# Splitting the softplus of a scan block over two schedule slots of ScalarE

## The edit

The eight passes stay in slot -9. The exponential and the logarithm go to slot -8, at the place where the call stands in ScalarE's order: behind that slot's gate-weight copy and `decay`, ahead of the drain of the embedding. The waits go with the piece that needs them.

```diff
-AT_DT_OUT = -9
+AT_SOFT = (-9, -9, -8, -8,)
...
-            def softplus(s, q):
-
-                act.wait_ge(dtin_landed, 16 * (s + 1))
-                act.wait_ge(S.drained, S.count("xb", s))
-                after(act, u_ready, s - 1)
-                after(act, dt_ready, s)
-                for dst, f in ((dt_[q % 2], ACT.Relu), (soft, ACT.Abs)):
+            def softplus(s, q, piece):
+
+                if piece == 0:
+                    act.wait_ge(dtin_landed, 16 * (s + 1))
+                    act.wait_ge(S.drained, S.count("xb", s))
+                    after(act, u_ready, s - 1)
+                if piece == 1:
+                    after(act, dt_ready, s)
+                if piece < 2:
+                    dst, f = ((dt_[q % 2], ACT.Relu), (soft, ACT.Abs))[piece]
                     for c in range(IC):
                         last = go(dst[:, c, :], dtin[:], f, scale=dtw[:, c:c + 1], bias=dtb[:, c:c + 1])
-                last.then_inc(soft_step, 1)
-                act.wait_ge(soft_step, 3 * s + 1)
-                go(soft[:], soft[:], ACT.Exp, scale=-1.0).then_inc(soft_step, 1)
-                act.wait_ge(soft_step, 3 * s + 2)
-                go(soft[:], soft[:], ACT.Ln, bias=1.0).then_inc(soft_step, 1)
+                    if piece == 1:
+                        last.then_inc(soft_step, 1)
+                if piece == 2:
+                    act.wait_ge(soft_step, 3 * s + 1)
+                    go(soft[:], soft[:], ACT.Exp, scale=-1.0).then_inc(soft_step, 1)
+                if piece == 3:
+                    act.wait_ge(soft_step, 3 * s + 2)
+                    go(soft[:], soft[:], ACT.Ln, bias=1.0).then_inc(soft_step, 1)
...
-                    for s, q in at(AT_DT_OUT):
-                        softplus(s, q)
+                    for piece in range(4):
+                        for s, q in at(AT_SOFT[piece]):
+                            softplus(s, q, piece)
```

## The computation

```python
xz = jnp.einsum('bld,ed->ble', x, in_proj_w)      # xb, z = halves of xz
...                                               # causal convolution of 4 taps
xb = jax.nn.silu(xc)
proj = jnp.einsum('bld,ed->ble', xb, x_proj_w)
dt_in = proj[..., :1]; Bp = proj[..., 1:1 + D_STATE]; Cp = proj[..., 1 + D_STATE:]
dt = jax.nn.softplus(dt_in * dt_w[:, 0] + dt_b)
dA = jnp.exp(dt[..., None] * A)
x_scaled = (xb * dt)[..., None] * Bp[..., None, :]
_, h = jax.lax.associative_scan(comb, (dA, x_scaled), axis=1)
y = jnp.einsum('bldn,bln->bld', h, Cp) + xb * D_param
```

## Where the time went without the edit

| what | value |
| --- | --- |
| median of 3 runs | 5629.7 us (5628.28 to 5631.26) |
| the profiled execution, its own time | 5629.32 us |
| its span in the profile | 5627.5 us |
| granted TensorE clock, mean | 0.909 |
| busy TensorE matmul / weight load | 4786.2 us (85%) / 4177.9 us (74%) |
| busy GpSimd | 4455.1 us (79%) |
| busy ScalarE | 3935.9 us (70%) |
| busy VectorE | 3742.6 us (67%) |
| chain that ended last | PE 33%; DVE 31%; ACT 23%; issue 9%; POOL 3% |

### Profiler output for the unedited kernel

One profiled execution on the slowest core, in us unless ns is written; L12 is line 12 of the kernel. 1 busy time (PEld: TensorE's weight loads), 2 busy tenths in 40 slices (PEclk: granted clock), 3 DMA queues, 4 the chain that ended last, 5 costly groups with the idle time before them and its releaser, 6 DMA issues.

```text
span 5627.5 us, 92000 instructions
## 1 busy us (share of the span) xinstructions
PE 4786.2 (85%) x31488; PEld 4177.9 (74%) x31488; DVE 3742.6 (67%) x7504; ACT 3935.9 (70%) x9282; POOL 4455.1 (79%) x3336
## 2 busy tenths in 40 slices
PE   4788888888888888888888888888888888888897
PEld 4677777777777777777777777777777777777776
DVE  3666666667667667667666666666676676676663
ACT  4777677677677777676676676776777776766752
POOL 5988878888788788788788788887887887887860
PEclk7899999999999989999999999999999999999987
DMA  4222222222222222222222222222222222222110
GB/s 108 57 46 60 66 54 59 66 54 57 68 49 60 68 51 60 59 61 60 53 66 60 54 59 67 54 57 68 50 60 69 49 60 65 54 60 54 56 38 24
DMA packets 730610, 328.77 MB, mean 58 GB/s; under 512 B 631543, under 2 KB 655393, under 8 KB 729889
## 3 DMA queue, kind: packets, MB, share of 16 engines
q1 hardware_dynamic: 730144, 322.89, 23.4%
HBM read 307.88 MB, written 14.90 MB: 57 GB/s over the span
## 4 chain that ended last, share of the span: by engine, by line
PE 33%; DVE 31%; ACT 23%; issue 9%; POOL 3%; SPq 1%; DVEq 0%; DMA 0%; ACTq 0%; POOLq 0%
DVE X L1063 13%; PE G L699 7%; PE SB L556 6%; ACT dA L867 5%; PE YB L579 4%; PE G L600 4%; DVE nmx L1110 3%; PE SB L658 3%; PE G L619 2%; PE G L671 2%; ACT dt L851 2%; ACT soft L851 2%; DVE hg L1179 2%; ACT y L882 2%; ACT pr L931 2%
## 5 line engine op out<-in xcount | busy, mean ns | idle before, releaser
L1063 DVE TENSOR_TENSOR_SCAN X<-dA,X 128x392 f32<-128x392 f32 x2048 | 1875.8, 958 | 1216.8 <-ACT dA L867 1181.7
L474 POOL TENSOR_TENSOR X<-X,Cb 128x784 f32<-128x784 f32 x1024 | 1893.4, 1849 | 4.6 <-DVE X L1063 4.6
L464 POOL TENSOR_TENSOR X<-u,Bb 128x784 f32<-128x784 f32 x1024 | 1894.9, 1850 | 2.1 <-DMA Bb<-proj_rows 2.1
L867 ACT ACTIVATE dA<-dt,negA 128x195 f32<-128x195 f32 x4096 | 1523.5, 418 | 287.4 <-DVE X L1063 249.1
L579 PE MATMUL YB<-idn,X 128*98 128x128 f32 x8192 | 1145.9, 288 | 29.0 <-POOL X L474 29.0
L579 PEld LDWEIGHTS YB<-idn,X 128*98 128x98 f32 x8192 | 974.9, 136 | 126.0 <-POOL X L474 105.3
L699 PE MATMUL G<-hg,we 128*128 128x196 f32 x4096 | 726.6, 334 | 79.0 <-DVE hg L1179 78.8
L699 PEld LDWEIGHTS G<-hg,we 128*128 128x128 f32 x4096 | 683.5, 192 | 89.9 <-issue 87.3
L556 PE MATMUL SB<-hT,win 128*128 128x196 f32 x2048 | 536.2, 435 | 183.2 <-ACT pT L946 164.6
L556 PEld LDWEIGHTS SB<-hT,win 128*128 128x128 f32 x2048 | 487.3, 259 | 213.2 <-ACT hT L808 191.4
L671 PE MATMUL G<-vs,pT 98*98 98x33 f32 x4096 | 419.4, 259 | 130.5 <-DVE att L1127 113.0
(11 more groups left out here) (147 smaller groups left out, 7284.5 us busy)
## 6 DMA issues: line engine op xcount, KB each, us to landing
Bb<-proj_rows SPq DMA_DIRECT2D x256, 392.0 KB, 4.5
Cb<-proj_rows SPq DMA_DIRECT2D x256, 392.0 KB, 3.8
Gb<-gate_rows SPq DMA_DIRECT2D x64, 784.0 KB, 4.6
px<-in_x SPq DMA_DIRECT2D x1024, 36.8 KB
out<-ob SPq DMA_DIRECT2D x64, 196.0 KB
dtin<-proj_rows SPq DMA_DIRECT2D x64, 98.0 KB, 2.8
we<-in_w_e SPq DMA_DIRECT2D x1, 2048.0 KB
proj_rows<-pj SPq DMA_DIRECT2D x64, 25.3 KB
```

Of the source, the lines that this page charges most:

```text
L464: tt(X[(GROUPS * s + g) % RING][:], u[q % 2][:, c:c + 1, :].broadcast_to([P, NG, T]), Bb[:, NG * ng:NG * (ng + 1), :], ALU.mult).then_inc( ...
L474: tt(t[:], t[:], Cb[:, n0:n0 + NG, :], ALU.mult).then_inc(prod_ready, 1)
L867: last = go(dA[i % DRING][:, j, 1:T], dt_[q % 2][:, c, 1:T], ACT.Exp, scale=negA[:, c, n:n + 1])
L1063: v.tensor_tensor_scan(t, dA[i % DRING].rearrange("p n t -> p (n t)"), t, 0.0, ALU.mult, ALU.add).then_inc(scan_done, 1)
```

## On the chip

Faster: a run takes 1.7% less time than it did.

The changed kernel takes 5529.16 us (median of 4 runs, 5522.53 to 5543.76) against 5630.02 us for the kernel before (4 runs, 5628.28 to 5631.26): a ratio of 0.9826, 95% interval 0.9812 to 0.9839. By the ratio that is 98 us less; the two medians lie 100.9 us apart. The profiled execution took 5522.53 us, the fastest of the four.

The account below looks back on a forecast made before the run. ScalarE was taken to bound the kernel around the change, with TensorE's input projection waiting on it. 62 periods times 1.28 us, 79 us off 5629.7, less little, gave 5551 us, range 5515 to 5590.

Parts of the forecast that it names:

- The next decay needs no load, and the return moves behind the drains: ScalarE: with copy and decay ahead of exponential and logarithm, that decay needs no table load; the return follows both drains.
- The load is worth 1.28 us an image, 79 us in all: ScalarE's path to the input projection: one table load of 1.28 us leaves it, 79 us over 62 periods.
- GpSimd gets the logarithm 1.8 us later and its slack absorbs that: GpSimd: waits 3.8 instead of 2.01 us for the logarithm; 3.0 us of idle before the output statistics absorb it.
- The later decay starts within 0.3 us of its old time: ScalarE, decay of the slot after, behind both drains: takes the return load yet starts within 0.3 us of before.
- The projection may partly escape the 0.5 clock: TensorE's input projection: partly leaving the 0.50 clock it runs at would give a few tens of us more.
- The clock as the way to slower: TensorE's output projection: 0.50 clock lasting through its 4.10 us loses about 2.3 us an image, 5772 us; slower 0.06.

## Looking back

### Why the prediction was right, and by how much it was off

The main cause of the gain (5630.0 to 5529.2 us, ratio 0.9826, 0.9812 to 0.9839): the return load of the exponential's activation table no longer stands on ScalarE's queue ahead of the two drains that the input projection waits for. With one tiny exponential behind the logarithm, which puts that load ahead of the two drains again and leaves the rest of the change as it is, the kernel took 5629.5 us. All of the gain depends on the place of that load. The load's move is not enough by itself: where in each image's period TensorE's clock drops decides how much of the time saved on ScalarE's queue shows in the end. The figures below by period are from the traces of the profiled executions, over the 49 periods in the middle of each, one period an image.

- *The next decay needs no load, and the return moves behind the drains.* Right. In the changed kernel the gate-weight copy, the decay and the exponential follow each other without a load, and 1.28 us of load stands behind the drain of the probabilities.
- *The load is worth 1.28 us an image, 79 us in all.* The right term, sized too small. The projection starts 9.64 us after the first softplus pass instead of 11.21: 1.57 us, and 62 x 1.57 is 97 us. The rest beyond the load of 1.28 us is lost overlap. From the copy's start to the decay's it took 1.62 us with the load between them and 0.22 without, so a load costs 1.40. Before, the exponential had to wait for the softplus passes to end, 3.68 us after their start; the copy that follows them now starts after 3.53, another 0.15.
- *GpSimd gets the logarithm 1.8 us later and its slack absorbs that.* Right in kind: it starts its sum 1.44 us later after the first pass and waits 3.39 us instead of 2.01, and 0.39 of its 4.29 us ahead of the output statistics is left in the period shown. The margin was smaller than the 1.2 us that the forecast implied, because the statistics came 2.45 us earlier and not 1.28.
- *The later decay starts within 0.3 us of its old time.* Right: 10.81 us after the first pass against 10.96.
- *The projection may partly escape the 0.5 clock.* It did: 4.3 us on average against 5.56. That gave little, because the bound moved. In 43 of the 49 periods of the changed kernel ScalarE reaches the first convolution tap, which reads the projection, without a wait: through the load, two decays and two drains, 14.64 us after the first pass. With the exponential and logarithm moved behind the drains the projection started 2.94 us earlier still, the tap stayed at 14.61 us, and the time fell by only 25 us, to 5504.2.
- *The clock as the way to slower.* The danger was real but in another place. The forecast put it at the output projection, which ran at 0.94 before. In the changed kernel the low level reaches at most 0.73 us into it, no further than before (0.79). It is TensorE's first 32 matmuls of the expert stage that catch it: 7.9 to 8.1 us instead of 5.54 in 10 of 49 periods, which then take 85.2 us, as long as before, and 5.9 to 7.0 us in another ten.

So the total came out near 62 times the path's share partly by luck. The six periods with the same time at the low level as before, and the same 5.56 us of projection, take 83.75 us instead of 85.32, 1.57 us less, which is the path alone. The others scatter from 82.17 to 85.48 us with the clock, and the mean of all, 83.43, happens to lie near that. With the logarithm alone moved, the projection started 1.45 us earlier than before, only 0.12 us later than in the full change, yet the kernel took 5623.2 us, because the expert products met the low clock in 46 of 49 periods. With nine matmuls added to TensorE's gaps ahead of those products, that kernel took 5470.1 and the full change 5465.7 us. And with 0.15 us more on ScalarE's queue ahead of the exponential, the changed kernel took 5597.2 us.

What stays open: what the change is worth with the clock held up throughout. No run kept it up in the kernel before, so how much of its 5630 us the added matmuls alone would take off, without the change, is not known. Nor is it shown why the low stretches lie at the same place in nearly every period before and wander after.

### What to carry to other kernels

A table load on an in-order activation queue costs what waits behind it: put the function from the other table last ahead of a gap, not ahead of a drain that another engine waits for, and, where a gap follows it, bring the old table back in the gap with a tiny activation. Here taking the softplus out of the tight stage, with two buffers for its input, returning the table early and moving one norm ahead on GpSimd gave 5321.6 us, and nine matmuls in TensorE's gaps 5265.4. When TensorE's clock moves between two levels inside a repeating schedule, a term of a tenth of a microsecond can be worth nothing or tens of microseconds; look at the spread of the periods in the trace, not only at their mean, before adding terms up.

### What the runs showed of the hardware that was not expected

- A table load took 1.28 us in every case (64 ahead of the logarithm, and 63 ahead of a decay before the change), and the queue lost 1.40 us with it. The Trainium skill's page "ScalarE: Activation LUTs", section "What ACT_TABLE_LOAD costs", gives about 1283 ns, which agrees, and adds a drain of about 1380 ns; no such drain shows in these traces, where the next activation starts 0.02 us after the load.
- The kernel before is insensitive at the point where the change acts: with 0.25 us more ahead of its projection it took 5633.2 us instead of 5629.5 (ratio 1.0007, 0.9998 to 1.0016), since a projection that starts later spends less of its time at the low clock. The changed kernel is oversensitive there: 0.15 us more made it 68 us slower.
- Idle time of TensorE ahead of a stage does not decide its clock alone. In the changed kernel 2.6 to 2.9 us of idle time stood ahead of the input projection in each of the 49 middle periods, and in 10 of them the projection still ran at the full clock (2.89 us). Ahead of the expert stage gaps of 2.20 and 1.01 us came before products that ran at 0.68 on average (8.09 us), and in the next period gaps of 2.20 and 1.26 us before products at 1.00 (5.54 us). Filling the gaps did keep the clock up there: with nine matmuls in them the products took 5.57 us on average. With the softplus out of the stage, the kernel with these matmuls had 4775 us of TensorE work and took 5265.4 us, the one without them 4657 us and 5321.6 us.
